# A decoder layer on eight cores: second-half LSTM steps through PSUM, other fillers, and the turning of the maxima behind the next scores

### What does this kernel compute?

```python
def step(carry, xg_t):                       # 56 steps, one after the other
    h, c = carry
    i, f, gg, o = jnp.split(xg_t + h @ W_hh.T, 4, axis=-1)
    c = jax.nn.sigmoid(f) * c + jax.nn.sigmoid(i) * jnp.tanh(gg)
    h = jax.nn.sigmoid(o) * jnp.tanh(c)
    return ((h, c), h)

x = x + self_attention(layernorm(x), weights_from(h of all steps))
q = layernorm(x) @ WQ                        # cross-attention, 16 heads
weights = softmax(q @ (ctx @ WK).T / sqrt(64))          # over 1500 rows
x = x + (weights @ (ctx @ WV)) @ WO + bO
h = gelu(onehot(argmax(xn @ W_router)) . (xn @ W1 + b1))     # xn = layernorm(x)
y = layer_norm(h @ Wo + bo + xn) * gamma + beta
```

### Which lines change?

In steps 26 to 55 ScalarE takes the tanh of three gates into a free part of the gates' PSUM bank and that of the fourth into SBUF, in two instructions; VectorE makes the new cell in three operations, each of which reads at most one operand from SBUF where it took both from there; the state reads its gate from PSUM. GpSimd's additions in rounds with a step no longer wait for the step's state. Four steps instead of five stand ahead of the loop, and the fillers there and in the loop change. The turning of the maxima goes behind the scores of the round, their spreading ahead of them. The late context splits are spread over several rounds. The preparation of the second half and the experts at the end are placed otherwise.

```diff
--- before.py
+++ after.py
@@ -47,7 +47,7 @@
 FIRST = 4
 END = SLOTS + WEIGH_LAG
 
-AHEAD = 5
+AHEAD = 4
 PAIRED = 8
 BATCHED = 6
 END_SUMS = 3
@@ -173,7 +173,7 @@
             "x_in0 x_in1 lstm_in rows_in_done fold_in ctxT_in0 ctxT_in1 ctxT_in2 ctxT_in3 nat_in0 nat_in1 nat_in2 nat_in3 ffn_in out_stored "
             "filler_made cleared identity_made ident_r_made ones_made minus_made indices_made index_step far_step hidden_made rel_step "
             "lstm_scaled ln_step ln_var rstd_done ln_done xT_ps xT_sb rows_ps rows_done "
-            "gates_ready tanhg_ready cell_step tanhc_ready h_ready folded folded_act folded_dve "
+            "gates_ready tanhg_ready forgot cell_step tanhc_ready h_ready folded folded_act folded_dve "
             "ctx_hi ctx_lo head_ps sigma_ps sig_exp_done sig_squared apart apart_sq mu_step gauss_arg gauss_exp gauss_sq self_ps norm_in norm_done x1_done "
             "bO_added q_ps q_hi_done q_lo_done "
             "scored copied maxed turned max_found spread subbed prob_done prob_added weighted tail_added sums_ps recip_done recip_out recip_home recip_spread recip_copied u_taken projected x2_done "
@@ -194,12 +194,12 @@
 
 
 
-        PREP_PE = {(P, 0): "head", (P + 5, 2): "attend", (P + 8, 1): "turn", **{(P + 10 + n, 0): n for n in range(4)}}
-        PREP_ACT = {(P, 2): "sigma", (P + 1, 2): "precision", (P + 3, 2): "square", (P + 4, 2): "weights", (P + 5, 0): "squares", (P + 8, 2): "turned",
-                    **{(P + 10 + n, 2): n for n in range(4)}}
+        PREP_PE = {(P, 0): "head", (P + 5, 2): "attend", (P + 8, 2): "turn", **{(P + 9 + n, 2): n for n in range(4)}}
+        PREP_ACT = {(P, 2): "sigma", (P + 1, 2): "precision", (P + 3, 2): "square", (P + 4, 2): "weights", (P + 5, 0): "squares", (P + 9, 0): "turned",
+                    **{(P + 10 + n, 0): n for n in range(4)}}
         PREP_DVE = {(P + 1, 0): "heads", (P + 1, 2): "shift", (P + 2, 0): "scan", (P + 3, 0): "difference",
                     (P + 4, 0): "argument", (P + 6, 0): "norm", (P + 6, 2): "add", (P + 6, 3): "stats", (P + 7, 0): "moments",
-                    (P + 7, 1): "variance", (P + 8, 0): "scale", **{(P + 11 + n, 1): n for n in range(4)}}
+                    (P + 7, 1): "variance", (P + 8, 0): "scale", **{(P + 10 + n, 1): n for n in range(4)}}
         PREP_POOL = {P + 6: "norm", P + 7: "power", P + 8: "bias"}
         BESIDE_ADD = {P + 2: ("mu_step", 7), P + 3: ("apart", 2), P + 4: ("gauss_arg", 2)}
         FFN_PE = {**{(F + n, 2): ("project", n) for n in range(4)}, (F + 8, 0): ("turn", 0), (F + 9, 2): ("logits", 0), (F + 13, 2): ("choose", 0), (F + 15, 2): ("bias", 0)}
@@ -212,9 +212,9 @@
         TABLES_AT = {2 + n: n for n in range(7)}
         SPLIT_AT = {(7 + 2 * n if n < 8 else 14 + n): n for n in range(PIECES * B)}
         SPLIT_LATE = [n for t, n in SPLIT_AT.items() if t > T[0] - 2]
-        LATE_SPLITS = 2
-
-        FILLED_ROUNDS = (13, 15)
+        LATE_SPLITS = {2 * n + 2: late for n, late in enumerate(SPLIT_LATE)}
+
+        FILLED_ROUNDS = (13, 14, 15, 16)
 
 
         SUMS_AT = {CH * (n + 1) + WEIGH_LAG + 1: n for n in range(UNITS - 2)}
@@ -280,6 +280,12 @@
         Y_BANK = (0, GATE_BANK)
         WARM_BANK = (4, 7)
         LN = {"1": 0, "2": 2, "3": 4, "y": 6}
+
+
+
+        ROOM = 4 * NT[1]
+        ifo_ps = ps[0:PE, GATE_BANK, ROOM:ROOM + 3 * B].rearrange("p (g b) -> p g b", b=B)
+        forget_ps = ps[0:PE, GATE_BANK, ROOM + 3 * B:ROOM + 4 * B]
 
         block = stack.enter_context(nc.Block())
 
@@ -398,9 +404,6 @@
                 if j == 0 or (n == UNITS - 1 and j >= LAST_POOL):
                     return
                 summed = prob_sum[:, n % 2, 0:NQ[unit(n)[0]]]
-                if c + EXP_LAG + 1 in STEP_AT:
-
-                    need(pool, "h_ready", STEP_AT[c + EXP_LAG + 1] + 1)
                 if c + EXP_LAG + 1 in BESIDE_ADD:
 
                     need(pool, *BESIDE_ADD[c + EXP_LAG + 1])
@@ -677,20 +680,20 @@
                     input_part(T[0], S, (2, 3))
                 if t in FOLD_AT:
                     fold(FOLD_AT[t])
+            pe.wait_ge(s["rows_done"], 1)
             prepare(0, "head")
             lstm_step(T[0])
-            pe.wait_ge(s["rows_done"], 1)
-            fill(2, WARM_BANK[0])
+            fill(3, WARM_BANK[0])
             lstm_step(T[0] + 1)
             prepare(0, "attend")
             fill(7, WARM_BANK[0])
             prepare(0, "turn")
+            fill(1, WARM_BANK[1])
+            prepare(0, 0)
             lstm_step(T[0] + 2)
-            prepare(0, 0)
-            lstm_step(T[0] + 3)
             prepare(0, 1)
             prepare(0, 2)
-            lstm_step(T[0] + 4)
+            lstm_step(T[0] + 3)
             prepare(0, 3)
 
             def beside(k, place):
@@ -704,12 +707,12 @@
                 if k in STEP_AT:
                     lstm_step(STEP_AT[k])
                 beside(k, 0)
+                if j == 2 and 0 < n <= UNITS:
+                    spread_max(n - 1)
+                if k < SLOTS:
+                    scores(k)
                 if j == 1 and 0 < n <= UNITS:
                     turn_max(n - 1)
-                if k < SLOTS:
-                    scores(k)
-                if j == 2 and 0 < n <= UNITS:
-                    spread_max(n - 1)
                 if k in FILLED_ROUNDS:
                     fill(1, WARM_BANK[1])
                 beside(k, 1)
@@ -727,19 +730,18 @@
             expert_bias(0)
             for n in range(4):
                 project(1, n)
-            for e in range(1, E):
-                expert(0, e)
+
+            expert(0, 1)
+            expert(0, 2)
             expert_bias(1)
-            need(pe, "recip_copied", UNITS - SENT)
-            fill(1, EXPERT_BANK[1][2])
+            turn_tokens("3", xn3, 1, FFN_BANK)
+            expert(0, 3)
             expert_bias(2)
-            turn_tokens("3", xn3, 1, FFN_BANK)
-            need(pe, "u_taken", UNITS)
-            fill(1, EXPERT_BANK[1][3])
-            expert_bias(3)
             logits(1)
             for e in range(E):
                 expert(1, e)
+                if e == 0:
+                    expert_bias(3)
                 if e == 1:
                     turn_hidden(0)
             output(0)
@@ -759,7 +761,11 @@
 
             def gates(t):
                 need(act, "gates_ready", t + 1)
-                a(gate_act[:, 0:4, :], gate_ps(t), ACT.Tanh).then_inc(s["tanhg_ready"], 1)
+                if t < T[0]:
+                    a(gate_act[:, 0:4, :], gate_ps(t), ACT.Tanh).then_inc(s["tanhg_ready"], 1)
+                else:
+                    a(ifo_ps, gate_ps(t)[:, 0:3, :], ACT.Tanh)
+                    a(gate_act[:, 3, :], gate_ps(t)[:, 3, :], ACT.Tanh).then_inc(s["tanhg_ready"], 1)
 
             def cell_tanh(t):
                 need(act, "cell_step", 2 * t + 2)
@@ -866,15 +872,13 @@
             gates(t + 1)
             cell_tanh(t + 1)
             prepare(0, "turned")
+            prepare(0, 0)
             gates(t + 2)
             cell_tanh(t + 2)
-            prepare(0, 0)
+            prepare(0, 1)
+            prepare(0, 2)
             gates(t + 3)
             cell_tanh(t + 3)
-            prepare(0, 1)
-            prepare(0, 2)
-            gates(t + 4)
-            cell_tanh(t + 4)
             prepare(0, 3)
 
             def beside(k, place):
@@ -904,9 +908,8 @@
                 if k in STEP_AT and len(COPIES[k]) < 2:
                     cell_tanh(STEP_AT[k])
                 beside(k, 1)
-                if k == LATE_SPLITS:
-                    for n in SPLIT_LATE:
-                        split_hi(n)
+                if k in LATE_SPLITS:
+                    split_hi(LATE_SPLITS[k])
                 if 0 <= k - EXP_LAG < SLOTS:
                     exponential(k - EXP_LAG)
                 beside(k, 2)
@@ -1002,6 +1005,13 @@
             def cell_update(t):
 
                 need(dve, "tanhg_ready", t + 1)
+                if t >= T[0]:
+                    v.scalar_tensor_tensor(forget_ps, ifo_ps[:, 1, :], 1.0, cell, ALU.add, ALU.mult).then_inc(s["forgot"], 1)
+                    v.scalar_tensor_tensor(cell_parts[:, 0, :], ifo_ps[:, 0, :], 1.0, gate_act[:, 3, :], ALU.add, ALU.mult).then_inc(s["cell_step"], 1)
+                    need(dve, "cell_step", 2 * t + 1)
+                    need(dve, "forgot", t - T[0] + 1)
+                    v.scalar_tensor_tensor(cell, forget_ps, 0.5, cell_parts[:, 0, :], ALU.mult, ALU.add).then_inc(s["cell_step"], 1)
+                    return
                 v.scalar_tensor_tensor(cell_parts[:], gate_act[:, 0:2, :], 1.0, gate_act[:, 3:5, :], ALU.add, ALU.mult).then_inc(s["cell_step"], 1)
                 need(dve, "cell_step", 2 * t + 1)
                 v.scalar_tensor_tensor(cell, cell_parts[:, 1, :], 0.5, cell_parts[:, 0, :], ALU.mult, ALU.add).then_inc(s["cell_step"], 1)
@@ -1009,7 +1019,7 @@
             def state(t):
 
                 need(dve, "tanhc_ready", t + 2)
```

(15 more changed lines are left out.)

### What does the profiler show before the change?

One profiled execution on the slowest core, in us unless ns is written; L12 is line 12 of the kernel. 1 busy time (PEld: TensorE's weight loads), 2 busy tenths in 40 slices (PEclk: granted clock), 3 DMA queues, 4 the chain that ended last, 5 costly groups with the idle time before them and its releaser, 6 DMA issues.

```text
span 272.8 us, 4368 instructions; the slowest of 8 cores (260.3 to 272.8 us)
## 1 busy us (share of the span) xinstructions
PE 249.5 (91%) x1399; PEld 174.5 (64%) x1402; DVE 186.9 (69%) x534; ACT 143.3 (53%) x364; POOL 106.7 (39%) x128
## 2 busy tenths in 40 slices
PE   1789993898989999999999999999998999999993
PEld 1457882577756667677687777666765666457552
DVE  2566566533585588889877977787559977983445
ACT  3244555223463466678566767776446676821032
POOL 6200000010000155457756667677446668840201
PEclk9999999999995599999999999999999999999979
DMA  4995337410000000011001020020010001000000
GB/s 111 255 323 170 103 104 212 124 34 0 1 2 0 0 2 2 1 15 19 1 4 30 0 28 7 0 33 0 2 28 8 1 3 37 0 0 1 2 0 17
DMA packets 14300, 11.48 MB, mean 42 GB/s; under 512 B 1424, under 2 KB 13248, under 8 KB 14277
## 3 DMA queue, kind: packets, MB, share of 16 engines
q1 hardware_dynamic: 14277, 11.20, 15.9%
HBM read 11.07 MB, written 0.13 MB: 41 GB/s over the span
## 4 chain that ended last, share of the span: by engine, by line
PE 81%; DVE 9%; issue 4%; ACT 3%; DMA 1%; POOL 1%; SPq 0%; DVEq 0%; POOLq 0%; ACTq 0%
PE ps L570 25%; PE ps L535 24%; PE ps L454 6%; PE ps L510 4%; PE ps L464 3%; PE ps L621 3%; PE ps L600 3%; PE ps L583 2%; PE ps L465 2%; PE ps L475 1%; PE ps L549 1%; DVE ring L1120 1%; PE ps L487 1%; PE ps L557 1%; ACT cell_t L766 1%
## 5 line engine op out<-in xcount | busy, mean ns | idle before, releaser
L412 POOL TENSOR_TENSOR prob_sum<-prob_sum,ring 125x416 f32<-125x416 f32 (+1 forms) x74 | 84.2, 1138 | 40.8 <-ACT ring L819 22.4
L570 PE MATMUL ps<-ring,ctx_nat 125*128 125x416 f32 (+1 forms) x192 | 87.8, 550 | 0.3 <-ACT ring L819 0.3
L815 ACT ACTIVATE ring<-ps 125x416 f32<-125x416 f32 (+1 forms) x96 | 51.7, 540 | 32.0 <-DVE run_max L1105 22.3
L1120 DVE TENSOR_TENSOR ring<-ring,ps 125x480 f32<-125x480 f32 (+2 forms) x113 | 60.5, 546 | 0.0
L819 ACT ACTIVATE ring<-ring 125x416 f32<-125x416 f32 (+1 forms) x96 | 54.5, 572 | 4.9 <-DVE ring L1120 4.9
L535 PE MATMUL ps<-q_hi,ctxT_hi 128*125 128x416 f32 (+1 forms) x96 | 56.1, 585 | 0.9 <-DVE q_lo L1082 0.9
L1105 DVE TENSOR_TENSOR run_max<-run_max,ps 125x480 f32<-125x480 f32 (+2 forms) x77 | 45.2, 586 | 6.9 <-PE ps L535 5.8
L570 PEld LDWEIGHTS ps<-ring,ctx_nat 125*128 125x128 f32 x192 | 36.0, 192 | 9.5 <-issue 5.1
L535 PE MATMUL ps<-q_lo,ctxT_hi 128*125 128x416 f32 (+1 forms) x96 | 37.0, 385 | 0.0
L535 PE MATMUL ps<-q_hi,ctxT_lo 128*125 128x416 f32 (+1 forms) x96 | 36.9, 385 | 0.0
L454 PEld LDWEIGHTS ps<-lstm_h,whh 22*20 22x20 f32 x448 | 17.5, 106 | 29.0 <-DVE lstm_h L1012 21.8
(11 more groups left out here) (149 smaller groups left out, 294.3 us busy)
## 6 DMA issues: line engine op xcount, KB each, us to landing
ctx_nat<-ctx SPq DMA_DIRECT2D x4, 750.0 KB
ring<-ctxT SPq DMA_DIRECT2D x2, 750.0 KB, 8.9
w_sb<-w SPq DMA_DIRECT2D x1, 1024.0 KB, 13.2
sum_recip<-recip_mem SPq DMA_DIRECT2D x4, 208.0 KB, 3.5
ctx_nat<-ctxT SPq DMA_DIRECT2D x1, 750.0 KB, 10.7
u_sum<-ctxT SPq DMA_DIRECT2D x1, 750.0 KB, 13.2
ring<-wqT SPq DMA_DIRECT2D x1, 512.0 KB, 4.4
ring<-wkT SPq DMA_DIRECT2D x1, 512.0 KB, 6.3
```

The lines of the kernel that those rows point to most:

```text
L412: g.tensor_tensor(summed, kept(c - 1) if j == 1 else summed, kept(c), ALU.add).then_inc(s["prob_added"], 1)
L570: mm(u_ps(n), ctx_nat[unit(n)[1]][0:CR, j, :], kept(c), start=(j == 0), stop=(j == CH - 1)).then_inc(s["weighted"], 1)
L815: a(kept(c), score_ps(c), ACT.Copy).then_inc(s["copied"], 1)
L1120: m = v.tensor_tensor(kept(c)[:, cols], kept(c)[:, cols], ps[0:CR, max_ps(n), cols], ALU.subtract)
```

### How long did it take before?

| what | value |
|---|---|
| time, median of 3 runs | 274.51 us (274.18 to 275.11) |
| the profiled execution, its own time | 274.54 us |
| its span on the slowest core, core 0 | 272.8 us |
| spans of cores 1 to 7 | 260.3, 267.3, 263.4, 262.1, 262.3, 267.3, 267.0 us |
| mean granted clock, cores 0 to 7 | 0.969, 1.000, 0.991, 0.982, 0.989, 0.989, 0.991, 0.991 |
| TensorE busy (matmuls) | 249.5 us, 91% |
| VectorE, ScalarE, GpSimd busy | 69%, 53%, 39% |
| chain that ended last | PE 81%, DVE 9%, issue 4%, ACT 3% |
| VectorE busy from 100 to 110 us on core 0 | 8.91 us |

### What happened to the run time?

The kernel now needs 3.0% less time.

| what | before | after |
|---|---|---|
| time | 274.2 to 275.1 us | 266.12 and 266.19 us |
| ratio | | 0.9698, 95% interval 0.967 to 0.9726 |
| slowest core in them, span | 272.8 us (profiled execution) | 264.4 and 264.5 us |
| fastest core in them, span | 260.3 us (profiled execution) | 263.3 and 262.1 us |

The change makes the kernel 3.0% faster, about 8.4 us. What it does is narrow the spread: the slowest core falls by more than 8 us, and the fastest core gets about 2 us slower. The two times of the changed kernel are two of six executions: in the other four, of 274.8 to 277.9 us, two cores of one die ran at a mean granted clock of 0.93 to 0.95, a slow state that executions of the kernel before showed as well, and executions in it are left out of the times and ratios in this document.

What follows compares the result with a forecast made beforehand. TensorE, busy 91% of the span, was taken to bound the kernel, and the slowest core to set the time. The terms summed as 274.5 - 5.3 - 1.5 - 0.5 + 1.3 = 268.5 us, range 264 to 275 us.

Steps and rivals of the forecast that it cites:

- the long fall: Core 0, 84 to 96 us: if scores and fillers hold the clock, about 12.5 us at half clock give back 5.3 us.
- the short fall near 80 us: Cores 2, 6 and 7, at 267 us, show a short low clock there and should come down too; no size given.
- The warmth ahead of the loop: First two pairs of tiles: warmth reached earlier may give 1.5 us.
- one step fewer: Ahead of the loop: one LSTM step fewer may give 0.5 us.
- The longer chain of the step: 30 LSTM steps: added tanh and VectorE operation cost 0.05 us on each of 26 inside the loop, 1.3 us together.
- The way to the other side: Loop: VectorE becomes the limit, 18 single rounds grow 0.2 us each, one core's clock still falls; about 277 us (slower: 0.15).
- The reordered end: Tail of the kernel: its new order was counted as nothing.

### Why was the prediction right in its direction and wrong in its sizes?

**The outcome and its main cause.** The changed kernel took 266.2 us against 274.5 us, a ratio of 0.9698 (0.967 to 0.9726), inside the predicted range of 264 to 275 us and 2.3 us below the predicted 268.5 us. The main cause is TensorE's clock on the slowest core, in two places. Ahead of the first scores, the queries (matmuls of 104 columns) now stand directly behind one filler more, and the clock rises to 2.4 GHz on every core before they end. Behind the first turning of the maxima, the long fall to 1.2 GHz is gone. With the front fillers put back as they were (one fewer behind the first step, none behind the turning of the tokens, the wait for the rows behind the heads), the changed kernel took 271.9 us; with order and fillers of the loop put back (maxima turned ahead of a round's scores, fillers in two rounds instead of four), 268.9 us. These two and the new place of the steps ahead of the loop, with the old form of the LSTM step, the old context splits and the old end, gave 266.8 us. In the kernel before, the front fillers alone gave 273.2 and 274.4 us, and with the loop's part 271.4 us.

**Why a part alone gives so little.** The metric is the slowest of eight cores, and the cores of one execution of the same program differ in when their clock changes. In 11 executions of the kernel before, the spans of the 88 cores ran from 260.0 to 274.9 us, with 19 of them over 271 us; in ten of the executions at least one core was over 272 us. So a part that keeps seven of eight cores fast leaves the time where it was. The profiled executions of the ten kernels show where the clock was low. "As before" and "new" stand for the part of the kernel that is named:

| what the kernel has | cores | where the clock was low |
|---|---|---|
| front fillers as before | 16 | until 70.9 us or later on 10 |
| new front fillers, a step between them and the queries | 24 | until 61.8 us or later on 6 |
| new front fillers, queries directly behind | 40 | until 59.2 us at most, on all |
| turning ahead of the scores, as before | 24 | 3.4 to 17.1 us behind the first turning on 17 |
| turning behind the scores, new form of the step | 32 | 3.4 us there on 13 |
| turning behind the scores, form of the step as before | 24 | nowhere there |
| end of the kernel as before | 32 | 3.4 us between 250 and 260 us on 10 |
| new end | 48 | nowhere there |

The Trainium skill, "TensorE: Matmul & The Clock Gate", section "What's actually happening", states that the activity monitor's window runs freely and does not start with the kernel, and that the point of the rise therefore varies by 500 ns either way. The trace agrees that it varies, but not by how much: in one execution of the kernel before the clock rose at 56.0 us on core 1 and at 71.9 us on core 0, and the same queries took 1.14 us on core 1 and 2.04 us on core 6. The measurement decides.

**The long fall, forecast to give back 5.3 us.** The forecast put the scores of one round into TensorE's wait of 1.28 us ahead of the first turning, and expected the clock to hold. The mechanism was right, the size a little large. Core 0 of before had a granted clock of 0.50 and 0.51 from 84 to 96 us; the twelve tiles behind the first turning (tiles 12 to 24) took 25.2 us there and 21.1 us on core 6 of the changed kernel, 4.1 us less. The wait is 0.64 us now, but the clock still falls on six of eight cores, for 3.4 us, which is worth 1.2 us (19.9 us on a core without the fall). The wait alone does not set the length of the fall: all eight cores of before waited 1.28 to 1.29 us, and the clock fell for 13.7 us on one, for 3.4 us on three and not at all on four. Cores 2, 6 and 7 of before, at 267 us, were forecast to come down with the short fall near 80 us gone. They came down to 264.1, 264.0 and 262.4 us, but on cores 2 and 6 the short fall stayed, and most of the 3 us came from the queries.

**The warmth ahead of the loop, forecast at 1.5 us and 0.5 us for one step fewer.** This is the term that was mis-sized most. The forecast named the first two pairs of tiles and not the queries ahead of them. Sixteen query matmuls took 3.74 us on core 6 of before and 2.03 us in the changed kernel. Up to the first tile the changed kernel gained 3.5 us, and in tiles 0 to 12 another 1.1 us, 4.6 us against the 2.0 us forecast. One step fewer gave none of it: on cores that ran the queries at 2.4 GHz the first tile was copied at 63.8 to 64.3 us before and at 64.2 to 65.1 us after.

**The longer chain of the step, forecast to cost 1.3 us.** The time of the kernel does not show this cost. The steady round is 1.75 us, against 1.76 us before; with the old form of the step put back the changed kernel took 266.9 us (0.972, interval 0.9666 to 0.9773). The state is ready 0.27 us ahead of its use, so the added instructions ate slack in the steady round. The stages show a small cost of another kind: on cores without a fall of the clock the new form costs 0.3 us in all, and the 3.4 us fall behind the first turning came with the new form alone, on 13 of 32 cores against none of 24. TensorE waited 0.63 us there with the new form and 0.56 us with the old one; whether this difference makes the fall is not shown. The way to the other side, with VectorE as the limit at 277 us, did not come about, as the steady round did not grow.

**The reordered turnings, counted only as a gain.** Tiles 24 to 95 took 122.6 us before and 124.5 us after. With the old order back they took 122.9 us in the changed kernel, and with the new order put into the kernel before 124.0 us. So the new order costs 1.4 to 1.6 us at the later turnings, and the form of the step 0.4 us. VectorE's reduction waits 1.3 us each time instead of 1.0 us, and TensorE waits for it with the weights of the spreading (4.2 us in six times, against 0.7 us in one). The prediction had no term for it.

**The reordered end, counted as nothing.** It is worth up to 2.0 us. From the last copy of scores to the end core 0 of before took 43.4 us, and the changed kernel takes 41.4 us on each of the six cores whose clock was not at 0.81 there. In the four kernels with the old order of experts, biases and fillers this stretch took 41.7 to 41.8 us where the clock held and 43.4 to 43.5 us on the ten cores of 32 where it fell to half for 3.4 us between 250 and 260 us; in the six kernels with the new order it fell there on none of 48. So 0.4 us of the 2.0 us are the order itself and 1.6 us the fall that it avoids. Why the clock falls there stays open, and the new end was not tried by itself: with old end, old splits and old step form together 266.8 us were measured.

The errors partly cancel, and that the sum came out near is in part luck: the long fall gave 4.1 us for 5.3, the warmth 4.6 us for 2.0, the step cost little of its 1.3 us, and where nothing stood the later turnings cost 1.9 us and the end gave 2.0 us.

### What carries over to other kernels?

On eight cores, look at the spread of the cores before the mean: where the slowest is several per cent above the fastest and the work is the same, find in which stretch its matmuls have twice the duration, and repair every such stretch, since one left over on one core keeps the time. Put wide matmuls directly behind fillers: with a step of eight small matmuls between them the clock stayed low on 6 of 24 cores, without it on none of 40. Moving work ahead of a handover filled the gap at the first turning and was paid for at each later one, 1.4 to 1.6 us in all, so it may be worth doing for the first one only (that was not tried).

### What did the runs show of the hardware that was not expected?

- The column of the granted clock reads 1.00 ahead of the first recorded change, also where the matmuls have the durations of 1.2 GHz (eight queries 2.04 us at a shown clock of 1.00, 1.14 us once it had risen).
- A step of the LSTM keeps TensorE's matmul pipe busy for 0.42 us by the trace, but with four columns for each matmul. With it between fillers and queries two of eight cores stayed at 1.2 GHz until 62 us, though TensorE's timeline lists no gap from 53.2 to 62.4 us.
- VectorE's first cell operation, on two operands in SBUF, took 0.22 us beside GpSimd's addition in the steady round of before. Over all steps of core 6 it took 144 to 156 ns with GpSimd idle and 153 to 464 ns beside an operation of GpSimd. The two operations that replace it, with at most one operand in SBUF, took 0.16 us and 0.14 us in the steady round, and as long beside GpSimd as without it. The Trainium skill, "GPSIMD Engine Reference", section "1. Specifications", says that GpSimd shares its SBUF interfaces with VectorE, with contention when a VectorE instruction has two SBUF inputs. The trace agrees, but the kernel's time did not move with it.
